# A hybrid block of convolution, attention and two expert mixtures: the score on ScalarE, two shared pairs behind the row tiles, and attention's second scores behind the values

**Trace summary.** The page is one execution under the profiler, slowest core; times in us unless marked ns, Lnnn a source line. Parts: engine busy times, 40 slices in busy tenths (PEclk is TensorE's granted clock), DMA queues, the critical chain, the costliest instruction groups (busy, mean ns, idle before and its releaser), DMA issues.

```text
span 557.1 us, 13051 instructions
## 1 busy us (share of the span) xinstructions
PE 481.1 (86%) x3852; PEld 375.3 (67%) x3852; DVE 372.5 (67%) x1178; ACT 262.6 (47%) x671; POOL 337.7 (61%) x458
## 2 busy tenths in 40 slices
PE   3989999897998999956898888888886998899980
PEld 1668778765665999934565656565664765899960
DVE  6598999686666566533676767676666567666543
ACT  3544444024452555525666666666443443455530
POOL 3455776278772466633977777776866884356640
PEclk9999999996999999995999999999897999899996
DMA  8999999951111233232000000000001111223319
GB/s 277 321 225 191 194 198 187 196 90 44 43 39 49 75 90 88 73 110 65 2 2 1 4 1 2 3 1 1 3 7 34 40 44 47 64 83 92 88 52 289
DMA packets 49666, 47.57 MB, mean 85 GB/s; under 512 B 4186, under 2 KB 45019, under 8 KB 49470
## 3 DMA queue, kind: packets, MB, share of 16 engines
q1 hardware_dynamic: 44320, 35.90, 29.5%
q0 software_dynamic: 4544, 9.35, 4.9%
q10 hardware_dynamic: 734, 1.50, 0.9%
HBM read 17.86 MB, written 28.87 MB: 84 GB/s over the span
## 4 chain that ended last, share of the span: by engine, by line
PE 56%; POOL 16%; issue 11%; DVE 8%; DMA 3%; ACT 3%; SPq 1%; DVEq 0%; POOLq 0%
PE bank L781 52%; POOL prod L739 5%; POOL wide L750 3%; POOL scores_odd L750 3%; PE bank L859 2%; POOL value_c L732 1%; PE bank L791 1%; DMA scores_odd<-routed 1%; PE bank L297 1%; DMA residual<-x 1%; POOL step_rstd L261 1%; DMA routed<-row_out,row_token 1%; POOL routed L660 1%; POOL spect_y L692 1%; DVE prod L1530 1%
## 5 line engine op out<-in xcount | busy, mean ns | idle before, releaser
L660 POOL DMA_INDIRECT routed<-row_out,row_token x78 | 74.5, 955 | 70.1 <-DVE row_token L1572 51.9
L781 PE MATMUL bank<-row_in_t,row_weights 128*128 128x128 f32 x624 | 85.4, 281 | 1.5 <-issue 1.2
L781 PEld LDWEIGHTS bank<-row_in_t,row_weights 128*128 128x128 f32 x624 | 77.2, 195 | 3.3 <-issue 2.7
L648 POOL DMA_INDIRECT sorted_rows<-rows,place x64 | 62.8, 980 | 21.8 <-issue 13.3
L781 PE MATMUL bank<-wide,weights_sb 128*128 128x512 f32 x128 | 62.3, 626 | 0.4 <-DVE residual L1810 0.4
L1229 ACT ACTIVATE row_silu<-bank 128x256 f32<-128x256 f32 x78 | 29.9, 384 | 48.8 <-PE bank L781 45.7
L1564 DVE TENSOR_SCALAR row_weights<-experts 128x512 f32 x78 | 33.9, 434 | 27.9 <-issue 24.0
L781 PE MATMUL bank<-experts,row_act 128*128 x312 | 49.1, 281 | 0.0
L1556 DVE TENSOR_TENSOR row_act<-row_silu,bank 128x256 f32<-128x256 f32 x78 | 32.8, 420 | 21.5 <-ACT row_silu L1229 12.0
L781 PE MATMUL bank<-normed_t,weights_sb 128*128 128x256 f32 (+1 forms) x112 | 43.5, 520 | 1.7 <-ACT normed_t L1185 1.7
L1185 ACT ACTIVATE wide<-bank 128x512 f32<-128x512 f32 x56 | 30.6, 593 | 28.5 <-PE bank L791 27.3
(11 more groups left out here) (184 smaller groups left out, 1082.6 us busy)
## 6 DMA issues: line engine op xcount, KB each, us to landing
sorted_rows<-zeros SPq DMA_DIRECT2D x1, 17028.0 KB, 96.5
row_in<-sorted_rows SPq DMA_DIRECT2D x78, 64.5 KB
rows<-routed SPq DMA_DIRECT2D x8, 256.0 KB, 5.0
scores_odd<-routed SPq DMA_DIRECT2D x8, 256.0 KB, 5.4
out<-residual SPq DMA_DIRECT2D x8, 256.0 KB, 4.6
routed<-row_out,row_token POOLq DMA_INDIRECT x78
tables_sb<-tables SPq DMA_DIRECT2D x1, 1024.0 KB, 9.4
experts<-rt_gate SPq DMA_DIRECT2D x1, 1024.0 KB, 18.7
```

What stands on the lines that cost most here:

```text
L648: pool.indirect_dma_start(sorted_rows, bass.IndirectOffsetOnAxis(ap=place[:, t:t + 1].bitcast(U32), axis=0), rows[:, t, :], None).then_inc ...
L660: pool.indirect_dma_start(routed, bass.IndirectOffsetOnAxis(ap=row_token[:, r:r + 1].bitcast(U32), axis=0), row_out[:, r, :], None).then_i ...
L781: return pe.matmul(out_, lhsT, rhs, start=start, stop=stop, **kw)
```

**Old kernel.**

| | us |
|---|---|
| median of 3 runs | 557.19 |
| profiled execution, its own time | 558.86 |
| its span in the trace | 557.1 |
| TensorE busy | 481.1 (86%) |
| VectorE busy | 372.5 (67%) |
| GpSimd busy | 337.7 (61%) |
| ScalarE busy | 262.6 (47%) |

**Reference program.**

```
x = u                                            # (16, 256, 128) fp32, 4096 tokens
x = x + hyena(layernorm(x))                      # projection, 3-tap conv, FFT filter, gate
x = x + ffn(layernorm(x))
x = x + linear_attention(layernorm(x))           # 16 heads of 8, causal
x = x + ffn(layernorm(x))

def ffn(x):                                      # H=128, I=256, E=8
    logits = x @ gate_w
    top_id, score = argmax(logits), sigmoid(max(logits))
    xs = x * score
    routed = (silu(xs @ rt_gate[top_id]) * (xs @ rt_up[top_id])) @ rt_down[top_id]
    shared = (silu(x @ sh_gate) * (x @ sh_up)) @ sh_down
    return shared + routed

def linear_attention(x):
    q, k, v = split(x @ w_attn); q, k = elu(q) + 1, elu(k) + 1
    S, z = cumsum_t(k_t (x) v_t), cumsum_t(k_t)
    return ((q_t S_t) / (q_t . z_t + 1e-6)) @ w_proj
```

**Modification.**

- The score becomes `0.5 * tanh(top / 2) + 0.5`, made by two ScalarE instructions in `scale_rows`; the GpSimd power and the two VectorE instructions go.
- Two shared pairs (6 and 7) instead of one run behind the row tiles, in other PSUM banks. Their first up half no longer stands among the last row tiles. In the second mixture six of the eight final `add_routed` stand behind the sum of pair 7. After the first mixture, pair 7's last product and its sum stand in the attention's pipeline.
- The pair loop becomes a hand-written sequence on each engine. The gating of the last pair comes ahead of `up(3)`, its rank after it, where the last rank came after `up(4)`. Row tile 1 no longer waits for the shared sums; row tile 3 does.
- In the attention, `att_scores(1)` and `att_turn_keys` move ahead of `att_project` on TensorE. ScalarE, VectorE and GpSimd are reordered too.

```diff
-GATE_AHEAD = 3
-TURN_AHEAD = GATE_AHEAD + 1
-APPLY_AHEAD = GATE_AHEAD + 2
-SHARED_LATER = (1, 1)
+LATER = PAIRS - 2
...
-        later_silu_banks, later_up_banks, later_down_bank = (bank[5], bank[2]), (bank[0], bank[3]), bank[1]
+        row_turn_banks = ((bank[0], bank[2]), (bank[0], bank[1]))
+        row_up_banks = ((bank[3], bank[4], bank[5], bank[1]), (bank[4], bank[5], bank[3], bank[2]))
...
# GpSimd
-            def exp_minus_top(k):
-                K = PAIRS * m + k
-                pool.wait_ge(e_route, routed_to("top", m, k))
-                wait(pool, e_score, 2 * (K - 1))
-                pool.tensor_tensor(exp_top[:, K % 2, :], inv_e[:], top[:, K % 2, :], ALU.pow).then_inc(e_exp, 1)
...
-            pipelined([(2, att_qz), (2, clear_future(0)), (5, att_rstd), (3, att_by_head),
-                             (2, clear_future(1)), ...
+            pipelined([(2, att_qz), (3, att_by_head), (2, clear_future(0)), (5, att_rstd),
+                             (2, clear_future(1)), ...
...
# TensorE
+            def pairs():
+                gate(3); turn(4); down(0); rank(3)
+                gate(4); up_half(1, 0); turn(5); up_half(1, 1); rank(4)
+                gate(5); down(1); turn(6); up_half(2, 0); rank(5)
+                gate(6); up_half(2, 1); turn(7); down(2); rank(6)
+                gate(7); up(3); rank(7); down(3)
+                for k in range(4, LATER):
+                    up(k)
+                    down(k)
...
-                if n == 1:
-                    pe.wait_ge(e_added, PAIRS * (m + 1) - SHARED_LATER[m])
...
+                if n == UP_BANKS - 1:
+                    pe.wait_ge(e_added, PAIRS * m + LATER)
...
-                pipelined([(3, each(row_turn)), (2, each(row_up_)), (0, each(row_down_)),
-                           (0, beside({RT - 3: first_half_later}))], RT)
-                pe.wait_ge(row_acted, RT * (m + 1))
-                up_half(PAIRS - 1, 1)
-                down(PAIRS - 1)
+                pipelined([(3, each(row_turn)), (2, each(row_up_)), (0, each(row_down_))], RT)
+                pe.wait_ge(row_acted, RT * (m + 1))
+                up(LATER)
+                down(LATER)
+                pe.wait_ge(row_copied_out, RT * (m + 1))
+                up(LATER + 1)
+                down(LATER + 1)
...
             pipelined([(2, att_scores(0)), (0, beside({15: third_gate}, 2)), (0, att_out),
                            (0, beside({14: first_gate, 15: third_rank}, 2)),
-                           (1, att_recip), (4, att_turn), (1, att_values), (0, beside({14: first_rank}, 2)),
-                           (0, beside({14: second_gate}, 2)),
+                           (1, att_recip), (4, att_turn), (1, att_values), (2, att_scores(1)), (2, att_turn_keys),
+                           (0, beside({14: first_rank}, 2)), (0, beside({14: second_gate}, 2)),
                            (4, att_project), (0, beside({14: first_shared}, 2)),
-                           (2, att_turn_keys), (2, att_scores(1)),
                            (2, att_state), (2, att_den), (0, beside({13: first_turn}, 2))], B, 2)
...
# ScalarE
             def scale_rows(k):
                 K = PAIRS * m + k
+                act.wait_ge(e_route, routed_to("top", m, k))
+                act.activation(half_top[:, K % 2, :], top[:, K % 2, :], ACT.Tanh, scale=0.5).then_inc(e_score, 1)
+                act.wait_ge(e_score, 2 * K + 1)
+                act.activation(score[:, k * PAIR:(k + 1) * PAIR], half_top[:, K % 2, :], ACT.Identity,
+                               bias=held[:, 13:14], scale=0.5).then_inc(e_score, 1)
...
-            pipelined([(4, att_apply), (1, att_wide), (2, att_scores_copy(0)), ...
+            pipelined([(1, att_wide), (4, att_apply), (2, att_scores_copy(0)), ...
...
-                            (4, att_features), (2, att_k), (4, att_v), (2, att_scores_copy(1)),
+                            (2, att_scores_copy(1)), (2, att_k), (4, att_features), (4, att_v),
...
# VectorE
-                dve.wait_ge(e_exp, K + 1)
-                dve.tensor_scalar(here, exp_top[:, K % 2, :], 1.0, None, ALU.add).then_inc(e_score, 1)
-                dve.wait_ge(e_score, 2 * K + 1)
-                dve.reciprocal(here, here).then_inc(e_score, 1)
...
-            pipelined([(4, att_shift), (1, att_state), (1, att_den), ...
-                            (2, att_mask(0)), (5, att_in), (0, att_add), ...
-                            (1, att_divide), ... (4, att_feature_sum), (3, att_k_sum),
-                            (2, att_mask(1)), (0, att_stats), ...
+            pipelined([(1, att_den), (1, att_state), (4, att_shift), ...
+                            (3, att_feature_sum), (2, att_mask(0)), (0, att_add), (5, att_in), ...
+                            (0, att_stats), (3, att_k_sum),
+                            (1, att_divide), ... (2, att_mask(1)),
+                            ...], B, 2, {-4: later_gate_up, -3: later_add})
...
-            for k in range(PAIRS):
+            add_routed(dve, 1, 0, PAIR)
+            gate_up(LATER + 1, 1)
+            add_routed(dve, 1, PAIR, PAIR)
+            add_shared(LATER + 1)
+            for k in range(2, PAIRS):
                 add_routed(dve, 1, k * PAIR, PAIR)
```

More of the change, by code:

```diff
@@ L378, in hybrid_block, with later @@
         down_banks = (bank[1], bank[2])
-        later_silu_banks, later_up_banks, later_down_bank = (bank[5], bank[2]), (bank[0], bank[3]), bank[1]
-        def shared_is_later(m, k):
-            return k >= PAIRS - SHARED_LATER[m]
+        row_turn_banks = ((bank[0], bank[2]), (bank[0], bank[1]))
+        row_up_banks = ((bank[3], bank[4], bank[5], bank[1]), (bank[4], bank[5], bank[3], bank[2]))
+        def later(first, second, k, b):
+            return (first if k == LATER else second)[b]
         def silu_bank(m, k, b):
-            return later_silu_banks[b] if shared_is_later(m, k) else silu_banks[m][b]
+            r = row_up_banks[m]
+            return later((r[3], r[0]), (r[2], bank[6]), k, b) if k >= LATER else silu_banks[m][b]
         def up_bank(m, k, b):
-            return later_up_banks[b] if shared_is_later(m, k) else up_banks[m][b]
+            t, r = row_turn_banks[m], row_up_banks[m]
+            return later((t[0], r[1]), (bank[7], r[3]), k, b) if k >= LATER else up_banks[m][b]
         def down_bank(m, k):
-            return later_down_bank if shared_is_later(m, k) else down_banks[m]
+            if k >= LATER:
+                return row_turn_banks[m][1] if k == LATER else row_up_banks[m][0]
+            return down_banks[m]
         row_in = sb("row_in", [P, RING, D + 1])
@@ L717, in _ @@
                              (1, each(spectrum_sums)), (-1, each(pair_rstd)),
[L718 to L722, removed]
+                             (0, beside({7: first_send}))], PAIRS)
+            for k in range(1, PAIRS):
+                send_rows(k)
             result_rows()
@@ L846, in down, with up @@
                 last.then_inc(e_down, 1)
-            def step(n):
-                one_step([(GATE_AHEAD, gate), (0, shared_first(m, up)), (GATE_AHEAD, rank), (TURN_AHEAD, turn),
-                          (0, shared_first(m, down))], n)
+            def up(k):
+                up_half(k, 0)
+                up_half(k, 1)
+            def pairs():
+                gate(3)
+                turn(4)
+                down(0)
+                rank(3)
+                gate(4)
+                up_half(1, 0)
+                turn(5)
+                up_half(1, 1)
+                rank(4)
+                gate(5)
+                down(1)
+                turn(6)
+                up_half(2, 0)
+                rank(5)
+                gate(6)
+                up_half(2, 1)
+                turn(7)
+                down(2)
+                rank(6)
+                gate(7)
+                up(3)
+                rank(7)
+                down(3)
+                for k in range(4, LATER):
+                    up(k)
+                    down(k)
             def row_turn(n):
@@ L855, in row_turn @@
                 wait(pe, row_copied, N - 1)
-                if n == 1:
-                    pe.wait_ge(e_added, PAIRS * (m + 1) - SHARED_LATER[m])
-                pe.transpose(bank[n % 2][:, 0:P], row_in[:, r, 0:D], ident).then_inc(row_turned, 1)
+                pe.transpose(row_turn_banks[m][n % 2][:, 0:P], row_in[:, r, 0:D], ident).then_inc(row_turned, 1)
             def row_up_(n):
@@ L865, in row_up_ @@
                 wait(pe, row_acted, N - UP_BANKS + 1)
+                if n == UP_BANKS - 1:
+                    pe.wait_ge(e_added, PAIRS * m + LATER)
                 for b in range(2 * IB):
-                    last = mm(pe, bank[2 + n % UP_BANKS][:, b * P:(b + 1) * P],
+                    last = mm(pe, row_up_banks[m][n % UP_BANKS][:, b * P:(b + 1) * P],
                               row_weights[:, N % WEIGHT_BUFS, b * P:(b + 1) * P], row_in_t[:, r, :])
@@ L1004, in tables_there @@
                 pe.wait_ge(tables_loaded, 16)
```

(139 more changed lines are left out.)

65 lines of the change are left out of this document (18 added, 47 removed).

**Forecast.** The prediction took TensorE to bound the kernel, with gains from its gaps or work moved into idle time. From 557.2 us it took 9.5 net for the mixtures and 4.5 for attention: 543.2 us, range 532 to 555.

**Outcome.** New time over old: 0.9618, so faster.

The changed kernel takes 539.01 us (median of 4 runs, 533.78 to 541.17). Its ratio to the kernel before is 0.9618, with a 95% interval of 0.9518 to 0.9718: 3.8% faster, about 21 us. Medians are of all runs of a kernel, while ratios compare fast runs alone, those within 1.5% of the kernel's fastest. The profiled execution took 537.48 us, with a span of 535.7 us against 557.1.

A forecast was written before the change was run, and what follows sets the result against it.

The forecast's parts named there:

- the order of the attention: Attention, about 14 sequences: second scores behind the values hide VectorE's mask under the projection; 11 us at best, 4.5 counted.
- TensorE's wait of 0.78 us for VectorE's mask: Attention, each sequence: the first scores wait 0.78 us for VectorE's mask of the second scores; 11 us at best.
- The mechanism named: Attention: with the second scores behind the values, VectorE's mask is made under the projection; 11 us at best, 4.5 counted.
- 14 us of gain: Both mixtures, ahead of the rows: moved pair, earlier gating and less GpSimd work gain 7 us per mixture, 14 together.
- 4.5 us given back: Behind the mixtures' last row tile: late pairs in series cost 2 us after the first mixture, 2.5 at the end.
- Pair 6 behind the rows: Mixtures: shared pair 6, 8.0 us in all on TensorE, leaves the way of the row tiles; part of 7 per mixture.
- Giving back 2 us after the first mixture and 2.5 us at the end: Late pairs end about 2 us after attention could start; at the end six routed adds wait for the shared sum, 2.5.
- The score on ScalarE: Mixtures: GpSimd loses one power of 1.08 us per pair, so the last row sends finish sooner; no separate gain given.
- the strongest way to slower: ScalarE: if Tanh and Silu cannot stay loaded together, two table loads per pair, 41 us, about half on path: 564 us.

**Why the time lay in the range and its split did not hold.**

The prediction was 543 us, 532 to 555, faster; the kernel took 539.0 us. The range held and the direction too. The gain was 21 us (3.8%, uncertain by 1.0%) where 14 were predicted, and its parts held less well.

**The main cause is the order of the attention, and it was sized at less than a third.** The prediction gave it 4.5 us. With the old order put back on all engines of the attention, and everything else as changed, the kernel took 552.8 us: the order is worth 15.5 us of the 21, uncertain by 7. Between the traces of the kernel before and the changed one, the attention took 158.3 and 146.5 us, 11.7 us less. The step that failed is the size of this term. The prediction took TensorE's wait of 0.78 us for VectorE's mask, once per sequence, as 11 us at best, and counted a little under half because the other engines are reordered too. The wait went in full: over 11 sequences TensorE waited 8.6 us for the mask before and not at all after. The period fell by 1.05 us, from 9.27 to 8.22. Of this, 0.82 us is idle time of TensorE (1.11 to 0.29 us per sequence) and the rest is in the busy time of its matmuls. Over 12 sequences that is 11.9 us between the kernel with the old order and the changed one. The rest came where the prediction had no term: the attention's start, from its first transpose to its first values, took 16.7 us instead of 22.3, and its end gave back 3.2 us (31.1 against 27.9). Of the 5.6 us at the start, 4.2 are busy time of the same 67 matmuls, at a granted clock of 0.90 instead of 0.69. What raised the clock there was not tested by itself. A better bound for the steady stretch was in the window of that stretch read from the trace before the change: 109.6 us less 96.6 busy is 13 us of idle time, not 9 (11.8 periods x 0.78).

**Why it needs all engines.** The reason given for counting half of it ran the other way. The mechanism named was that with the second scores moved on TensorE the mask is made under the projection. With that move kept and only the orders of ScalarE, VectorE and GpSimd put back, TensorE still waited 1.0 us for the mask in each sequence, and 0.9 us more for the keys that ScalarE copies. The steps that the engines pass to each other must stand in orders that fit on both sides. With TensorE's order alone put back the kernel took 587.0 us, with ScalarE's alone 575.1 us, with those of ScalarE, VectorE and GpSimd 566.4 us, against 552.8 us with all four put back. With ScalarE's alone put back, TensorE starts the second scores at 344.73. ScalarE, whose next instruction belongs to the projection behind them, idles 3.54 us until 347.03 and copies the scores at 348.48, 3.75 us after their start; in the changed kernel the copy comes 1.20 us after it. The Trainium skill states in "PSUM — Partial Sum Buffer", section "Engine vs sequencer instructions", that ScalarE, VectorE and GpSimd take their queues strictly first in, first out. By that rule an instruction that is not ready holds all behind it, and this trace agrees: ScalarE waits 37.9 us in 9 waits (within 90 us), and in each of them the second scores, whose copy stands behind, had been started 2.3 us before the wait ended.

**The mixtures: nearly right by the trace, too high by the undo.** The prediction counted 14 us of gain and 4.5 us given back, 9.5 net. The landmarks of the two traces give 6.3 and 9.2 us ahead of the last scatters, and 2.5, 1.4 and 2.0 us given back at the attention's start, at the second mixture's start and at the kernel's end: 9.6. But with the attention in its old order, the changed mixtures were worth 5.9 us (552.8 us, ratio 0.9895), uncertain by 4. Most of the difference is in the attention: with the old order it took 160.9 us (247.16 to 408.03) behind the new first mixture against 158.3 in the kernel before, 1.2 us more at its start and 1.3 us more at its end, with the same period of 9.27 us. The prediction did not have this cost. Why it arises is open.

- Pair 6 behind the rows: held. The prediction took 8.0 us out of the way of the rows and counted 7 per mixture for all changes ahead of the rows. With only pair 6 put back ahead of the rows, the first row transpose of the second mixture came 6.0 us later after the first send (57.1 us against 51.05), and the kernel took 548.8 us, its span being 6.6 us longer than the changed kernel's.
- Giving back 2 us after the first mixture and 2.5 us at the end: held, with 2.5 and 2.0 us in the traces. At the start of the attention VectorE's product for pair 7 stands ahead of the add that opens it. At the end six routed adds, 3.69 us, stand behind the last shared sum, as counted.
- The score on ScalarE: undersized. The prediction saw in it 1.08 us of GpSimd per pair, and no term of its own came of it. With only the score put back on GpSimd and VectorE the kernel took 549.5 us, about 12 us more, uncertain by 7; the span was 11.5 us longer. ScalarE then waits 11.9 us for the score in the pairs of the second mixture, with SiLUs behind it.
- Tanh and SiLU: the strongest way to slower, two table loads per pair and 564 us, did not come. The changed kernel has 4 table loads of 1283 ns, as the kernel before, with 16 Tanhs among the SiLUs. The Trainium skill says the same of the cost in "ScalarE: Activation LUTs", section "What ACT_TABLE_LOAD costs", about 1283 ns for the load itself; and its section "Table sets: the hidden batching unit" says that functions of one set share one load. By that rule the trace shows that Tanh and SiLU share one here.

The parts do not add: putting back pair 6 alone or the score alone costs about 12 us each (6.6 and 11.5 us by the spans of the traces), though all of the mixtures' changes together are worth 5.9, or 9.6 by the landmarks. That the total of 539 us lay within the range is in part luck. The attention's miss was +11.0 us and the mixtures', by the undo, -3.6, so they partly cancelled; the rest of the miss fitted into a range of 23 us. Besides, runs of the changed kernel lay between 533.8 and 541.2 us, and the kernel before took 559.2 us at the median in the comparison where the prediction set out from 557.2.

**What to carry to other kernels.**

When the engines run written-out orders, change the order of a hand-over on the producer and on the consumer together, and judge the pair: here one half alone lost 11 to 37 us against the old order on all engines, and all together won 15.5. As a first bound on what a reordering gains in a steady stretch, take all idle time of the bound engine there, not only the one wait that the profile names. A few-element computation can belong on the engine that consumes it, if that engine has room: two ScalarE instructions of 0.20 and 0.30 us took a chain over three engines off the path of the row scaling.

**What the runs showed of the hardware that was not expected.**

A reordering moved the granted clock, and not in step with the length of the gaps. In the attention it is 1.00 of 2.4 GHz in the steady part of the kernels before and after, with TensorE 88% and 96% busy. It is 0.82 with TensorE's order alone put back, where TensorE waits 1.9 us for the keys in each sequence, and 0.89 with ScalarE's, where that wait is 0.9 us. With the orders of ScalarE, VectorE and GpSimd put back TensorE waits 0.9 us for the keys and 1.0 us for the mask, and the clock is 0.97. What sets it stays open. At the attention's start the same 67 matmuls took 16.91 us busy at 0.69 and 12.67 us at 0.90. So a reordering can cost or earn more than the waits it makes or removes.

In the first mixture the first row send of the changed kernel waited 5.63 us for the transfer that clears the sorted rows, and started at 123.33 against 121.19 before; in the traces of the six kernels with one part put back that send started between 120.85 and 122.85 and waited for ScalarE's rows instead. So about 2 us of the first mixture's later start probably belong to that transfer and not to the change.
